# Leaky products of two tiles on GpSimd, negations on VectorE, and fillers behind the first turns of two graph attention layers

**Profiler page.** How to read it: one execution, slowest core, us unless ns; L and a number is a source line. 1 busy time by engine, 2 the same in 40 slices (tenths; PEclk the granted TensorE clock), 3 DMA queues, 4 the chain that set the end, 5 groups by cost and what they waited for, 6 DMA issues and landing times.

```text
span 416.2 us, 7964 instructions; the slowest of 8 cores (412.9 to 416.2 us)
## 1 busy us (share of the span) xinstructions
PE 381.0 (92%) x3112; PEld 198.2 (48%) x3112; DVE 312.8 (75%) x572; ACT 305.1 (73%) x477; POOL 163.2 (39%) x140
## 2 busy tenths in 40 slices
PE   7877999999997889999999999999999899689684
PEld 6763333334354344444454544444433467466553
DVE  4689999999766897777778777878515766785783
ACT  4799799999834697676768676868644757966982
POOL 3205799999920564343334343444500001000003
PEclk9978999999999999999999999999999999699787
DMA  5790000000000000000000000000000000000001
GB/s 104 222 224 13 0 2 0 0 2 0 1 2 1 0 2 2 2 2 0 2 2 2 2 2 0 2 2 2 2 0 1 2 2 2 0 2 2 1 2 27
DMA packets 9333, 6.58 MB, mean 16 GB/s; under 512 B 7120, under 2 KB 8272, under 8 KB 9296
## 3 DMA queue, kind: packets, MB, share of 16 engines
q1 hardware_dynamic: 9296, 6.07, 6.3%
HBM read 5.81 MB, written 0.26 MB: 15 GB/s over the span
## 4 chain that ended last, share of the span: by engine, by line
PE 49%; DVE 11%; ACT 5%; issue 3%; DVEq 0%; POOL 0%; ACTq 0%
PE bank L717 12%; PE bank L875 11%; PE bank L690 8%; DVE l_prob L662 5%; PE bank L729 4%; PE bank L1558 3%; ACT l_prob L1732 2%; PE bank L1543 2%; PE bank L905 2%; PE bank L1499 2%; DVE l_pt L709 2%; ACT l_prob L669 1%; PE bank L892 1%; PE bank L866 1%; ACT l_prob L1726 1%
## 5 line engine op out<-in xcount | busy, mean ns | idle before, releaser
L680 POOL TENSOR_SCALAR l_prob<-l_prob,l_rowinv 128x1024 f32<-128x1024 f32 x64 | 71.6, 1119 | 90.1 <-DVE l_rowinv L676 88.3
L669 ACT ACTIVATE l_prob<-l_prob,l_negmax 128x1024 f32<-128x1024 f32 x72 | 82.5, 1146 | 32.0 <-DVE l_negmax L662 32.0
L662 DVE CUSTOM_DVE_ANT_0 l_prob<-bank,mask 128x1024 f32<-128x1024 f32 x72 | 87.5, 1217 | 12.9 <-PE bank L875 11.6
L163 POOL TENSOR_TENSOR l_r<-l_r,l_ex 128x1024 f32<-128x1024 f32 x32 | 75.7, 2391 | 23.1 <-ACT l_ex L542 23.0
L690 PEld LDWEIGHTS bank<-ident,l_prob 64*128 64x128 f32 x1152 | 44.6, 138 | 53.0 <-issue 35.0
L709 DVE COPY l_pt<-bank 128x512 f32<-128x512 f32 x72 | 49.4, 686 | 26.3 <-PE bank L690 26.3
L875 PE MATMUL bank<-y,xt 64*128 64x512 f32 x256 | 63.4, 606 | 0.9 <-DVE l_negmax L662 0.6
L702 ACT ACTIVATE l_pt<-bank 128x512 f32<-128x512 f32 x72 | 42.5, 591 | 18.2 <-PE bank L690 17.4
L690 PE MATMUL bank<-ident,l_prob 64*128 64x64 f32 x1152 | 49.9, 225 | 3.9 <-DVE l_pt L709 3.5
L717 PE MATMUL bank<-l_pt,twin 128*64 128x512 f32 x224 | 52.6, 600 | 0.0
L536 ACT ACTIVATE l_r<-l_zc,l_nagg 128x1024 f32<-128x1024 f32 x32 | 36.7, 1145 | 7.0 <-DVE l_zc L378 6.8
(11 more groups left out here) (299 smaller groups left out, 560.1 us busy)
## 6 DMA issues: line engine op xcount, KB each, us to landing
pairs<-in_adj_dram SPq DMA_DIRECT2D x4, 1024.0 KB, 13.6
l_ww<-in_L_gnn_Wh_dram SPq DMA_DIRECT2D x2, 256.0 KB, 17.8
x<-in_x_dram SPq DMA_DIRECT2D x1, 256.0 KB, 3.5
l_r<-in_L_gnn_H_dram SPq DMA_DIRECT2D x1, 256.0 KB, 3.8
l_wo<-in_L_gnn_W_out_dram SPq DMA_DIRECT2D x1, 256.0 KB, 16.0
out_dram<-x SPq DMA_DIRECT2D x1, 192.0 KB, 2.4
l_w_in<-in_L_gnn_W_dram SPq DMA_DIRECT2D x2, 32.0 KB, 2.8
l_fcw<-in_L_gnn_fcW_dram SPq DMA_DIRECT2D x2, 32.0 KB, 6.9
```

Source lines behind the costliest of these rows:

```text
L163: nc.gpsimd.tensor_tensor(r[s % 4][:], r[s % 4][:], ex[s % 2][:], ALU.add).then_inc(S["t_done"], 1)
L662: self.nc.vector.tensor_tensor_reduce(out=self.prob[i % 4][:], in0=score, in1=mask, scale=-1.0, scalar=3.0e38, op0=ALU.add, op1=ALU.min, a ...
L669: self.nc.scalar.activation(self.prob[i % 4][:], self.prob[i % 4][:], ACT.Exp, bias=self.negmax[:, c], scale=-1.0, accum_out=self.rowsum[: ...
L680: self.nc.gpsimd.tensor_scalar(self.prob[i % 4][:], self.prob[i % 4][:], self.rowinv[:, i % 4:i % 4 + 1], 1.0, ALU.mult, ALU.mult).then_in ...
```

**Old kernel.**

| what | value |
|---|---|
| median of 3 runs (lowest to highest) | 417.75 us (417.35 to 418.52) |
| the profiled execution: its own time | 417.93 us |
| its span, slowest core (all cores) | 416.2 us (412.9 to 416.2) |
| busy TensorE, VectorE, ScalarE, GpSimd | 381.0, 312.8, 305.1, 163.2 us |
| granted TensorE clock, slowest core, 358 to 365 us (layer 2) | 0.58 |
| the same, 384 to 391 us and 391 to 399 us (layer 3) | 1.00 and 0.57 |
| the same, 399 to 412 us | 0.99 |

**Task.**

```python
def _L2_gnn_ref(x, adj, weight, a, bias):           # layer 2 (L3 below: layer 3)
    h = jnp.einsum('bni,io->bno', x, weight)         # 8 x 1024 x 64
    e_src, e_dst = h @ a[:D, 0], h @ a[D:, 0]
    e = jax.nn.leaky_relu(e_src[:, :, None] + e_dst[:, None, :], negative_slope=0.2)
    e = adj[None, :, :] * e                          # diagonal of adj set to 1
    return jnp.einsum('bij,bjd->bid', jax.nn.softmax(e, axis=-1), h) + bias

def _L3_gnn_ref(h, adj, W, a):
    Wh = jnp.einsum('bnf,of->bno', h, W)
    e = jax.nn.leaky_relu(e1[:, :, None] + e2[:, None, :], negative_slope=0.2)
    att = jax.nn.softmax(jnp.where(adj[None, :, :] > 0, e, NEG), axis=-1)
    return jax.nn.elu(jnp.einsum('bij,bjo->bio', att, Wh))
...
x = x + layer(jnp.maximum(_layernorm(x), 0.0), ...)
```

**Patch.** In each of the two layers, tiles 3 and 7 leave ScalarE's lean. VectorE copies the spread row from PSUM to a spare buffer in two halves, the first ahead of ScalarE's first product and the second behind it, each guarded by a semaphore. GpSimd makes the leaky product of tiles 3 and 7 from the copy in three instructions (add, minimum times slope - 1, add), into buffers of their own. In layer 2 the eight negations go from GpSimd to VectorE. TensorE gets six filler matmuls behind the turns of tiles 0 and 1.

```diff
--- before.py
+++ after.py
@@ -1422,14 +1422,18 @@
     COLS = F + 2
     PIECES = ((0, 2), (2, 2), (4, 2), (6, 1), (7, 1))
     SPLIT = (0, 2, 4, 6, 7)
+    POOLED = (3, 7)
     DONE = ((slice(0, 4), 2), (slice(4, 6), 3), (slice(6, NT), 5))
 
-    def __init__(self, nc, ctx, x, hx, mask, pairs, ident, fold, eps, name, weights, prob, pt, banks, parts, warm):
+    def __init__(self, nc, ctx, x, hx, mask, pairs, ident, fold, eps, name, weights, prob, pt, spare, banks, parts, warm):
         sb = lambda n, s: ctx.enter_context(nc.sbuf_tensor(f"{name}_{n}", s, F32))
         sem = lambda n: nc.alloc_semaphore(f"{name}_{n}")
         self.nc, self.x, self.hx, self.mask, self.pairs = nc, x, hx, mask, pairs
         self.ident, self.fold, self.eps, self.weights, self.prob, self.pt = ident, fold, eps, weights, prob, pt
         self.weighted, self.warm = weights.bias is not None, warm
+        self.d_rows, self.rest, self.pooled = spare[:, 0], spare[:, 1], spare[:, 2:2 + len(self.POOLED)]
+        self.d_copied, self.pool_sum, self.pool_rest, self.pool_leaned = (
+            sem(n) for n in ("d_copied", "pool_sum", "pool_rest", "pool_leaned"))
         self.x_t = sb("x_t", [F, N])
         self.w_other, self.early = sb("w_other", [F, F]), sb("early", [P, 1])
         self.w_all, self.w_d = sb("w_all", [F, self.COLS]), sb("w_d", [F, P])
@@ -1572,6 +1576,8 @@
 
         for i in range(NT - 1):
             turn_tile(i)
+            if i in (0, 1):
+                keep_busy(self.ps_out[1][:, 0:P], 6)
             if i in (4, 6):
                 fold_piece(i // 2 - 2)
             if i in (2, 4):
@@ -1598,13 +1604,25 @@
 
         def edges(i):
             p, c = prob[i % 4][:], slice(i, i + 1)
-            dve.wait_ge(self.leaned, i + 1)
+            if i in self.POOLED:
+                n = self.POOLED.index(i)
+                leaned = self.pooled[:, n]
+                dve.wait_ge(self.pool_leaned, n + 1)
+                if i >= 4:
+                    for j in range(2):
+                        dve.wait_ge(self.turned[j], i - 3)
+            else:
+                leaned = p
+                dve.wait_ge(self.leaned, i + 1 - sum(k < i for k in self.POOLED))
             if weighted:
-                nc.vector.tensor_tensor_reduce(out=p, in0=p, in1=self.pairs[:, i, :], scale=1.0, scalar=-3.0e38,
+                nc.vector.tensor_tensor_reduce(out=p, in0=leaned, in1=self.pairs[:, i, :], scale=1.0, scalar=-3.0e38,
                                                op0=ALU.mult, op1=ALU.max, accum_out=self.peak[:, c])\
                     .then_inc(self.peaked, 1)
+                dve.wait_ge(self.peaked, i + 1)
+                nc.vector.tensor_scalar(self.negmax[:, c], self.peak[:, c], -1.0, None, ALU.mult)\
+                    .then_inc(self.masked, 1)
             else:
-                nc.vector.tensor_tensor_reduce(out=p, in0=p, in1=self.mask[:, i, :], scale=-1.0, scalar=3.0e38,
+                nc.vector.tensor_tensor_reduce(out=p, in0=leaned, in1=self.mask[:, i, :], scale=-1.0, scalar=3.0e38,
                                                op0=ALU.add, op1=ALU.min, accum_out=self.negmax[:, c])\
                     .then_inc(self.masked, 1)
 
@@ -1653,8 +1671,14 @@
         nc.vector.tensor_copy(self.x_t[:, self.halves[1]], self.ps_d[0:F, self.halves[1]]).then_inc(self.xt_copied[1], 1)
         dve.wait_ge(self.v_made, 1)
         copy_values(0, 0, 1)
+        dve.wait_ge(self.d_made, 1)
+        nc.vector.tensor_copy(self.d_rows[:, self.halves[0]], self.ps_d[:, self.halves[0]])\
+            .then_inc(self.d_copied, 1)
         dve.wait_ge(self.v_made, 2)
         copy_values(0, 1, 3)
+        dve.wait_ge(self.leaned, 1)
+        nc.vector.tensor_copy(self.d_rows[:, self.halves[1]], self.ps_d[:, self.halves[1]])\
+            .then_inc(self.d_copied, 1)
         for i in range(NT):
             edges(i)
             if i == 0:
@@ -1712,12 +1736,15 @@
             act.wait_ge(self.d_made, q + 1)
             if q == 0:
                 act.wait_ge(self.v_copied, 1)
+                act.wait_ge(self.d_copied, 1)
             last = fn(prob[0][:, self.halves[q]], self.ps_d[:, self.halves[q]], ACT.Prelu,
                       bias=self.values[:, 0, F:F + 1], alpha=self.SLOPE)
             if q == 1:
                 last.then_inc(self.leaned, 1)
 
         def lean(i):
+            if i == 1:
+                act.wait_ge(self.d_copied, 2)
             if i in (1, TPH):
                 act.wait_ge(self.v_copied, (0, 1, TPH).index(i) + 1)
             if i >= 4:
@@ -1756,7 +1783,7 @@
         for q in range(2):
             lean_first(q)
         for i in range(NT):
-            if i + 1 < NT:
+            if i + 1 < NT and i + 1 not in self.POOLED:
                 lean(i + 1)
             if i >= 1 and i - 1 in self.SPLIT:
                 untie(i - 1)
@@ -1781,20 +1808,28 @@
     def gpsimd(self, pool):
         nc, x = self.nc, self.x
 
-        def negate(i):
-            c = slice(i, i + 1)
-            pool.wait_ge(self.peaked, i + 1)
-            nc.gpsimd.tensor_scalar(self.negmax[:, c], self.peak[:, c], -1.0, 1.0, ALU.mult, ALU.mult)\
-                .then_inc(self.masked, 1)
+        def lean(n, i):
+            out = self.pooled[:, n]
+            pool.wait_ge(self.v_copied, 2 if i < TPH else 3)
+            nc.gpsimd.tensor_scalar(out, self.d_rows, self.values[:, i, F:F + 1], None, ALU.add)\
+                .then_inc(self.pool_sum, 1)
+            pool.wait_ge(self.pool_sum, n + 1)
+            if n >= 1:
+                pool.wait_ge(self.pool_leaned, n)
+            nc.gpsimd.tensor_scalar(self.rest, out, 0.0, self.SLOPE - 1.0, ALU.min, ALU.mult)\
+                .then_inc(self.pool_rest, 1)
+            pool.wait_ge(self.pool_rest, n + 1)
+            nc.gpsimd.tensor_tensor(out, out, self.rest, ALU.add).then_inc(self.pool_leaned, 1)
 
         if self.weighted:
             pool.wait_ge(self.weights.loaded, self.weights.loads)
             pool.wait_ge(self.norm.centred, len(self.norm.parts))
             nc.gpsimd.tensor_tensor(x[:], x[:], self.weights.bias[:].unsqueeze(1).broadcast_to([P, NT, F]), ALU.add)\
                 .then_inc(self.biased, 1)
-            for i in range(NT):
-                negate(i)
-        else:
+        pool.wait_ge(self.d_copied, 2)
+        for n, i in enumerate(self.POOLED):
+            lean(n, i)
+        if not self.weighted:
             for q in range(2):
                 self.pool_finish(pool, q)
 
@@ -1826,7 +1861,7 @@
             banks = [own.enter_context(nc.psum_tensor(f"bank{i}", [P, N], F32)) for i in range(4)]
             at = Attention(nc, own, "l1", banks)
             edge = lambda name, weights, parts, warm: EdgeLayer(nc, own, x, hx, mask, pairs, ident, fold, eps, name, weights,
-                                                          at.prob, at.pt[0], banks, parts, warm)
+                                                          at.prob, at.pt[0], at.pt[1], banks, parts, warm)
             layer2 = edge("layer2", weights2, ((0, 4), (4, 4)), 4)
             layer3 = edge("layer3", weights3, ((0, 4), (4, 2), (6, 2)), 2)
             layer3.stored = nc.alloc_semaphore("stored")
```

**Effect.** Run time went up by 3.2%.

The changed kernel takes 431.25 us (median of 4, 430.44 to 431.48) against 417.71 us before: a ratio of 1.0318, interval 1.0302 to 1.0334. It is 13.5 us slower. The forecast was 418.1 us, with a range that ended at 420.4.

A forecast was written before the change was run, and what follows sets the result against it. No engine was taken to bound the whole loop; the chain of waits changes between ScalarE, VectorE and a half-clock TensorE. 2 x (1.2 - 1.2) + 0.2 + 0.2 = +0.4 us gave 418.1 us, 8 in 10 between 415.9 and 420.4.

The forecast's parts named there:

- GpSimd's price: Last two layers, tiles 3 and 7: two passes 1.1 + 1.1 us, addition at most 2.4; tile 3 not waited for.
- The two half copies move the first exponential by 1.2 us: Start of each of the last two layers: copies of 0.7 + 0.7 us less 0.2 slack delay the first exponential 1.2 us.
- Taking tile 3's product off ScalarE brings little forward: Tile 3: 1.1 us leaves ScalarE, but its maximum still follows VectorE's copy of turned tile 1, so little is gained.
- Taking tile 7's brings nothing: Tile 7: the maximum of tile 6 ends when ScalarE would be ready anyway, so nothing is gained.
- The fillers hold the clock through the third turn and return 1.2 us per layer: Mid-layer: TensorE at full clock returns up to 2.6 us per layer; 1.2 us counted, as VectorE's order then binds.
- The way to slower that was thought the strongest: Fillers don't hold the clock or push turns back; both 1.2 us starts stay, 420.4 us; chance of slower 0.32.
- The negations cost 0.2 us: Layer 2: negations on VectorE replace a hop of about 0.2 us by as much and lengthen busy VectorE: 0.2 us.
- the rest of the sum: Both layers' copies against fillers, 2 x (1.2 - 1.2), plus 0.2 negations, plus 0.2 for layer 2's smaller return: +0.4 us.

**Why the prediction was wrong.**

The main cause of the loss: GpSimd needs 10 to 11 us for tile 3's leaky product, not the 4.6 us that were summed, and tile 3 is wanted before that. The copy of the spread row ends at 391.3 us in layer 3; VectorE is ready for tile 3 at 398.5, and the product is there at 402.3. VectorE stands idle for it 2.5 us in layer 2 and 3.8 us in layer 3, and the chain with it. With no product on GpSimd and all the rest of the change in place the kernel took 417.9 us; with tile 7's product alone there 418.9 us; with tile 3's alone 427.2 us; with both 431.3 us.

Against the kernel with tile 7 alone on GpSimd, on a core where TensorE's clock held, the two layers of the changed kernel's slowest core are 13.1 us longer (38.40 + 37.63 less 33.32 + 29.57). By the starts of the exponentials these are:

- 6.5 us until tile 3's exponential (2.73 and 3.77): the wait for the product.
- 1.9 us from tile 3's to tile 5's (0.93 in each layer). TensorE is idle during the wait, 4.57 us ahead of the fourth turn in layer 3, and comes back at a granted clock of 0.61: that turn takes 1.04 us and half a sum 1.97 us, where 0.71 and 1.08 us are the lengths at the full clock.
- 3.3 us from tile 5's to tile 6's (1.42 and 1.88). GpSimd is late with tile 7 too, and its addition now lies just ahead of tile 6's maximum. In layer 3 that maximum took 3.09 us instead of 1.22 and ended 1.08 us behind the addition.
- 1.5 us at the end of layer 3, again at a clock of 0.64.

The first item is shown by the runs with one tile each. The third was taken away by the run with tile 3's product alone on GpSimd: tile 6's maxima took 1.22 us there, and the kernel 4.1 us less than the changed one. On that run's slowest core layer 3 is 3.3 us shorter than on the changed kernel's, 1.8 us by tile 6's exponential and 1.5 us behind it, so the fourth item went with the third. Layer 2 is no shorter: tile 6's exponential started 1.4 us earlier, but TensorE was granted 0.50 from 368 to 372 us. The second item is read from the traces alone.

The steps of the prediction, one by one:

- **GpSimd's price: 1.1 + 1.1 + 2.4 us, "over 5 us for tile 3, so it isn't waited for". This is the step that failed.** The addition was right at 2.35 us, and so was the room: 7.2 us in layer 3, from the end of the copy until VectorE was ready. But the first pass took 3.75 to 3.92 us, the second 3.64 to 4.63. The price had been taken from layer 1's pass, which has the same name and the same size, but does two multiplications in place. With two multiplications in each of the two passes they took 1.9 to 2.2 us, VectorE waited 0.2 us at most and the kernel took 423.8 us: 7.4 of the 13.5 us came back, and 5.9 us stayed though the wait was gone. In what stayed are maxima of VectorE that take 2.51 and 2.70 us instead of 1.22 beside GpSimd's addition, and on the slowest core 2.6 us of layer 2, where the granted clock was 0.64 and not 1.00 as on five others. With a single multiplication in each they still took 2.8 to 3.9 us and the kernel 428.3 us. The trace of before held a better price, in this very layer: GpSimd's `min` and `add` on 256 and on 128 elements, below. The difference of 0.44 us for 128 elements is 3.4 ns each, and 1024 elements would make 3.7 us, an estimate that meets the 3.64 us measured for the second pass (minimum and multiplication).

```profile
406.25 1.08 POOL L1701 TENSOR_SCALAR layer_e<-layer_e 128x256 f32<-128x256 f32 x1 [34.87 <-ACT layer_e L1748]
...
410.26 0.64 POOL L1701 TENSOR_SCALAR layer_e<-layer_e 128x128 f32<-128x128 f32 x1 [1.43 <-ACT layer_e L1748]
```

- **No collision of GpSimd with VectorE was priced.** In layer 1 none is to be seen: VectorE's maxima there, which read PSUM and one tile, have a mean of 1217 ns. In the last two layers a maximum reads two tiles of SBUF. In the changed kernel those that GpSimd's work met took up to 3.09 us instead of 1.22, and its first pass, which met a maximum every time, was about 1 us longer for it if it costs what a single multiplication does (2.77 us where no maximum held it up): an estimate. The Trainium skill, SBUF — State Buffer, section "Who interferes with whom", says that a VectorE instruction with two SBUF inputs contends with a GpSimd instruction that reads SBUF. It calls the shared ports an exclusive lock and says that the order of issue decides who is blocked. The trace agrees for the addition: the maximum that started 0.35 us behind it ended 1.08 us after it. It agrees the other way round too: a pass of 3.64 us that started 0.08 us behind a maximum took 4.63 us. Of VectorE's modes with two ports the same section says that the first holds the ports for its whole instruction. Taken over to the maxima here, that doesn't hold for GpSimd's first two passes, and the measurement decides. In layer 2 of the changed kernel a maximum that started behind a pass of 3.64 us took 2.01 us and ended 1.5 us before that pass:

```profile
356.83 3.64 POOL L1819 TENSOR_SCALAR l_pt<-l_pt 128x1024 f32<-128x1024 f32 x1
...
356.94 2.01 DVE L1618 CUSTOM_DVE_ANT_0 l_prob<-l_prob,pairs 128x1024 f32<-128x1024 f32 x1
```

- **The two half copies move the first exponential by 1.2 us.** About right: 0.96 us in layer 3 (it started 3.68 us behind VectorE's first copy of values before, and 4.64 us after), 0.85 us in layer 2, with the shorter way of the negation in it.
- **Taking tile 3's product off ScalarE brings little forward.** Right as far as can be seen. With two multiplications in each of the first two passes, tile 3's exponential started 12.15 us behind that copy in layer 3, 0.20 us of it a wait for the product, against 11.99 us with ScalarE's own product.
- **Taking tile 7's brings nothing.** Right: with tile 7 alone on GpSimd the kernel wasn't faster than with none (418.9 and 417.9 us).
- **The fillers hold the clock through the third turn and return 1.2 us per layer.** Right in size on a core where nothing else disturbs the clock: alone in the kernel before they returned 1.05 and 1.44 us, and the stretches granted 0.58 and 0.57 before had 1.00. The time, which is that of the slowest core, fell by 0.4% (417.4 us), as three of the cores lost 1.6 us again at the start of layer 3. In the changed kernel they still held the clock for the third turn and the first half sum, and it was lost again behind the wait. The way to slower that was thought the strongest, fillers that don't hold the clock, isn't what happened.
- **The negations cost 0.2 us.** It fits, on one core of each run: going from the fillers alone to tile 7 alone on GpSimd adds 0.90 us to layer 2, which has them, and 0.67 us to layer 3.

Without GpSimd's products the rest of the sum comes close: 418.1 us was forecast, and the kernel with all of the change but these takes 417.9 us. As the fillers' return only partly reached the slowest core, that closeness is no proof of each term.

**What to carry to other kernels.**

Price an instruction of GpSimd by a row with the same arithmetic, not with the same name and size: on 128x1024 f32 the same opcode took 1.1 us with two multiplications in place and 3.6 us with a minimum and a multiplication. Work moved off a busy engine needs its whole latency ahead of the first reader. The same product of 10 to 11 us cost 9 us at tile 3, which had room for 7.2 us, and about 1 us at tile 7. And a late helper costs more than its wait: TensorE was granted 0.61 of its clock behind it, and GpSimd's next addition slid in front of a maximum of VectorE.

**What the runs showed of the hardware.**

- One GpSimd opcode on 128x1024 f32 has several prices: 1.12 us (two multiplications in place, layer 1), 1.89 to 2.19 us (two multiplications into another tile, beside VectorE's maxima), 2.77 to 2.85 us (one multiplication; 3.74 to 3.91 us where a maximum of VectorE held it up), 3.64 us (minimum and multiplication; 4.63 us behind a maximum of VectorE). How much of the step from 1.12 to 1.89 us is the other output tile and how much VectorE wasn't separated.
- A pass with one tensor input took longer than the addition with two (2.77 us at least against 2.35 us; two multiplications took less, 1.12 and 1.89 us). The Trainium skill, GPSIMD Engine Reference, section 4.1 "Engine selection", calls one-input work roughly line-rate and two-input work about twice as slow as VectorE. The addition fits the latter (VectorE's 1024-element instructions take 1.22 us). Of the one-input passes, if line-rate is taken as those 1.22 us, only the 1.12 us of layer 1's two multiplications fit the former. The single multiplication and the minimum with a multiplication don't, and the measurement decides.
- Fillers in two gaps of 1.5 to 1.8 us brought TensorE's granted clock in the stretch behind them from 0.57 to 1.00. Elsewhere the same kernel's cores still differed in when the clock fell, so that of the 2.5 us that one core gained the kernel's time shows 0.4% (interval 0.1 to 0.7%), about 1.6 us.
